# First group's stacked rows projected by TensorE from repeated weight columns, first maxima's load issued by ScalarE

### What is the reference?

```python
# attention over 16 batches: C = 256 channels, T = 512 positions, 16 heads of 16
Q, K, V = (einsum('oc,bct->bto', W, x) for W in (Wq, Wk, Wv))       # per head [512, 16]
att = einsum('bhqd,bhkd->bhqk', Q, K) / sqrt(16) + b
att = softmax(att * m + (1 - m) * -1e30)                            # m: mask over k
y = einsum('bhqk,bhkd->bhqd', att, V)                               # back to [16, 256, 512]
# feed-forward with ternary weights (groups of 64), hidden 2048
gate, up = split(einsum('bsd,hd->bsh', y, ternary(w_gate_up)))
h = silu(gate) * up
return x + einsum('bsh,dh->bsd', rms_norm(h), ternary(w_proj))
```

### Which lines change?

The weight columns of group 0's heads are copied, 48 rows' worth repeated per head, into `parts` (leading part by ScalarE, rest by GpSimd). TensorE projects with them, so that each result bank has the rows of two heads already at their stacked places, and VectorE writes them to `qk_even` with a sign column that picks the leading part or the rest for each row. The ordinary projections follow, with other banks, and still go through DRAM for groups 1 to 3. Batch 0's rests and the filling of `vx` move from VectorE to GpSimd, the bias steps on VectorE move ahead of the weights' rests, SyncE's loads of group 0's rows go, all bias loads come ahead of the stores, and the load of group 0's maxima is issued by ScalarE instead of SyncE.

```diff
+        def wide(part, side, k):
+
+            return parts[:, part, side, GH * HALF * k:GH * HALF * k + GH * HALF]
+
+        def wide_of(part, side, k):
+            return wide(part, side, k).rearrange("p (h r d) -> p h r d", r=HALF // DH, d=DH)
+
+        def wide_from(weight, side, k):
+            cols = weight[:, side, k, 0:GH * DH].rearrange("p (h d) -> p h d", d=DH)
+            return cols.unsqueeze(2).broadcast_to([P, GH, HALF // DH, DH])
+
...
-            store_first(0, 1)
-            store_first(2, 2)
             sp.wait_ge(bias_stored, 16)
-            load_bias(0, 0, 0)
+            for g in range(NG):
+                load_bias(0, 0, g)
+            for n, i in enumerate((0, 2, 1, 3)):
+                store_first(i, n + 1)
             sp.wait_ge(first_out[0], 32)
-            load_side(0, 0, 0)
+            load_side(0, 0, 1)
             sp.wait_ge(first_out[2], 32)
-            load_side(0, 1, 0)
-            store_first(1, 3)
-            store_first(3, 4)
-            load_bias(0, 0, 1)
-            load_side(0, 0, 1)
             load_side(0, 1, 1)
-            load_bias(0, 0, 2)
-            load_bias(0, 0, 3)
             for i in (1, 3):
                 sp.wait_ge(first_out[i], 32)
             for g in (2, 3):
...
+            def first_rest(n, i):
+                pool.wait_ge(first_lead, n + 1)
+                if i < 2:
+                    pool.wait_ge(first_copied, i + 1)
+                pool.tensor_tensor(first_l[i], first_f[i], first_h[i], ALU.subtract).then_inc(first_split, 1)
+
             split_x(0)
+            for side in range(2):
+                pool.wait_ge(wt_split, side + 1)
+                for k in range(CT):
+                    pool.tensor_copy(wide_of(1, side, k), wide_from(w_l, side, k)).then_inc(wide_split, 1)
+            pool.memset(vx[:, :, :, :, DH:2 * DH], 0.0).then_inc(v_fill, 1)
+            pool.wait_ge(v_fill, 1)
+            pool.memset(vx[:, :, :, :, DH:DH + 1], 1.0).then_inc(v_fill, 1)
+            for n, i in enumerate((0, 2, 1, 3)):
+                first_rest(n, i)
...
+                if i < 2:
+                    act.wait_ge(wt_lead, i + 1)
+                    for k in range(CT):
+                        act.activation(wide_of(0, i, k), wide_from(w_h, i, k), ACT.Copy).then_inc(wide_lead, 1)
...
+            for pair in range(GP):
+                act.wait_ge(direct_ready, pair + 1)
+                act.activation(direct_h[2 * pair], ring[2 * pair][:, :], ACT.Copy).then_inc(direct_lead, 1)
+            for pair in range(GP):
+                act.wait_ge(direct_scaled, pair + 1)
+                act.activation(direct_h[2 * pair + 1], direct_f[pair], ACT.Copy).then_inc(direct_lead, 1)
+            first_bank = (ring[4], ring[6], ring[5], av_ps)
             for n, i in enumerate((0, 2, 1, 3)):
                 if i < 2:
                     act.wait_ge(qk_ready, n + 1)
-                    act.activation(first_h[i], ring[i][:, :], ACT.Copy).then_inc(first_lead, 1)
-                    act.activation(first_f[i], ring[i][:, :], ACT.Copy).then_inc(first_copied, 1)
+                    act.activation(first_h[i], first_bank[i][:, :], ACT.Copy).then_inc(first_lead, 1)
+                    act.activation(first_f[i], first_bank[i][:, :], ACT.Copy).then_inc(first_copied, 1)
                 else:
                     act.wait_ge(k_copied, n // 2 + 1)
                     act.activation(first_h[i], first_f[i], ACT.Copy).then_inc(first_lead, 1)
...
+                    if batch == 0 and unit - 2 in turns and turns[unit - 2] == ("max", 0):
+                        load_max(act, 0, 0, 0)
...
-            rest_of_w(0)
+            dve.memset(sgn[:, :], 0.0).then_inc(sgn_step, 1)
+            dve.wait_ge(sgn_step, 1)
+            for odd in range(2):
+                dve.memset(sgn[HALF * odd:HALF * odd + 2 * DH, 0:1], -1.0).then_inc(sgn_step, 1)
+                dve.memset(sgn[HALF * odd + 2 * DH:HALF * odd + 3 * DH, 1:2], -1.0).then_inc(sgn_step, 1)
+            dve.wait_ge(sgn_step, 5)
+            for odd in range(2):
+                dve.memset(sgn[HALF * odd:HALF * odd + DH, 0:1], 0.0).then_inc(sgn_step, 1)
...
+            for i in range(3):
+                rest_of_w(i)
...
-            for n, i in ((1, 2), (3, 3)):
-                dve.wait_ge(qk_ready, n + 1)
-                dve.wait_ge(mask_in[0], 16)
-                dve.scalar_tensor_tensor(out=first_f[i], in0=ring[i][:, :], scalar=SCALE, in1=mask_b[:, 0, :],
-                                         op0=ALU.mult, op1=ALU.mult).then_inc(k_copied, 1)
-                first_rest(n - 1, i - 2)
-                first_rest(n, i)
-            dve.memset(vx[:, :, :, :, DH:2 * DH], 0.0).then_inc(v_fill, 1)
-            dve.wait_ge(v_fill, 1)
-            dve.memset(vx[:, :, :, :, DH:DH + 1], 1.0).then_inc(v_fill, 1)
+            def scale_first(out, bank, sem):
+                dve.scalar_tensor_tensor(out=out, in0=bank[:, :], scalar=SCALE, in1=mask_b[:, 0, :],
+                                         op0=ALU.mult, op1=ALU.mult).then_inc(sem, 1)
+
+            def direct_rows(pair, side, exact):
+
+                dve.wait_ge(direct_lead, GP * side + pair + 1)
+                for odd in range(2):
+                    rows = slice(HALF * odd, HALF * odd + ROW_BIAS)
+                    dve.scalar_tensor_tensor(out=qk[0][rows, side, pair, :], in0=direct_h[2 * pair + side][rows].bitcast(F32),
+                                             scalar=sgn[rows, side:side + 1], in1=exact[rows], op0=ALU.mult,
+                                             op1=ALU.add).then_inc(direct_done, 1)
+
+            dve.wait_ge(sgn_step, 7)
+            dve.wait_ge(mask_in[0], 16)
+            for pair in range(GP):
+                direct_rows(pair, 0, ring[2 * pair])
+            for pair in range(GP):
+                dve.wait_ge(direct_ready, GP + pair + 1)
+                scale_first(direct_f[pair], ring[2 * pair + 1], direct_scaled)
+            for pair in range(GP):
+                direct_rows(pair, 1, direct_f[pair])
+            dve.wait_ge(qk_ready, 2)
+            scale_first(first_f[2], ring[5], k_copied)
+            dve.wait_ge(qk_ready, 4)
+            scale_first(first_f[3], av_ps, k_copied)
...
+            def project_direct(pair, side, bank):
+
+                passes = [(part, xp, k) for k in range(CT) for part, xp in ((0, xh), (0, xl), (1, xh))]
+                for n, (part, xp, k) in enumerate(passes):
+                    last = pe.matmul(bank[:, :], wide(part, side, k)[:, P * pair:P * pair + P], xp[:, k, :],
+                                     start=(n == 0), stop=(n == len(passes) - 1))
+                last.then_inc(direct_ready, 1)
+
+            pe.wait_ge(x_split, CT)
+            for side in range(2):
+                pe.wait_ge(wide_lead, CT * side + CT)
+                pe.wait_ge(wide_split, CT * side + CT)
+                for pair in range(GP):
+                    project_direct(pair, side, ring[2 * pair + side])
             pe.wait_ge(wt_split, 3)
+            for i, bank in ((0, ring[4]), (2, ring[5]), (1, ring[6]), (3, av_ps)):
+                project_qk(0, i, bank)
+            pe.wait_ge(first_copied, 1)
             project_v(0, ring[4])
+            pe.wait_ge(k_copied, 1)
             project_v(1, ring[5])
-            pe.wait_ge(first_copied, 2)
-            pe.wait_ge(k_copied, 2)
-            pe.wait_ge(v_copied, 4)
 
             def step(batch, half, par, st, turns, exp, av, with_max, first=False):
...
-                    wait(pe, qkx_in[par][st], 16 * LOADS * (half + 1))
+                    wait(pe, qkx_in[par][st], 16 * LOADS * (half + 1) - (16 * (LOADS - 2) if par == 0 and st == 0 else 0))
...
+                    if first and st == 0 and j % TT == 0:
+                        pe.wait_ge(direct_done, 2 * GP + 2 + j // 2)
```

More of the change, by code:

```diff
@@ L63 @@
 TURN_UNIT = {turn: unit for unit, turn in TURNS.items()}
+FIRST_IN = [("direct", 0, 0), ("direct", 0, 1), ("direct", 1, 0), ("direct", 1, 1), ("v", 0), ("v", 1), ("tile", 1)]
 def happens(batch, what):
@@ L76, in place_banks @@
 def place_banks():
-    holder, bank_of, before = [None] * RING, {}, {}
+    holder, bank_of, before = [(0, what) for what in FIRST_IN], {}, {}
     for batch in range(NB + 1):
@@ L147, in attention @@
         rsum = sb("rsum", [P, 2, NH])
+        sgn = sb("sgn", [P, 2])
         y_s = at("y_s", [P, TT, C], F32, 92)
+        direct_h = [av_s[:, n, :].bitcast(F32R) for n in range(2 * GP)]
+        direct_f = [y_s[:, 2 * pair:2 * pair + 2, :].rearrange("p a c -> p (a c)") for pair in range(GP)]
         wf = at("wf", [P, CHUNKS, T], F32, 12)
@@ L190, in attention @@
         qkx_in = [[sem(f"qkx_in{par}_{g}") for g in range(NG)] for par in range(2)]
+        sgn_step = sem("sgn_step")
+        wide_lead = sem("wide_lead")
+        wide_split = sem("wide_split")
+        direct_ready = sem("direct_ready")
+        direct_scaled = sem("direct_scaled")
+        direct_lead = sem("direct_lead")
```

(48 more changed lines are left out.)

### What did one profiled run look like?

How to read it: one execution, slowest core, us unless ns; L and a number is a source line. 1 busy time by engine, 2 the same in 40 slices (tenths; PEclk the granted TensorE clock), 3 DMA queues, 4 the chain that set the end, 5 groups by cost and what they waited for, 6 DMA issues and landing times. The chain is left out here.

```text
span 1607.8 us, 24697 instructions
## 1 busy us (share of the span) xinstructions
PE 1562.0 (97%) x8332; PEld 971.4 (60%) x8332; DVE 1002.2 (62%) x1709; ACT 947.0 (59%) x1858; POOL 672.4 (42%) x696
## 2 busy tenths in 40 slices
PE   5899999999999999999999899999999999999998
PEld 4444444444444444444443688888888888888886
DVE  5888898899888988898899522323232322222242
ACT  2587778777877787778788543333333433333332
POOL 2544654465446544554435332424232332323222
PEclk8799999999999999999999999999999999999999
DMA  6555544564456445645475200201010010201010
GB/s 187 154 152 156 164 134 138 156 175 131 139 149 176 135 139 148 179 127 145 126 183 126 77 27 27 79 1 54 26 52 26 27 51 0 78 0 52 0 53 27
DMA packets 126872, 159.79 MB, mean 99 GB/s; under 512 B 39312, under 2 KB 64656, under 8 KB 126768
## 3 DMA queue, kind: packets, MB, share of 16 engines
q1 hardware_dynamic: 126224, 157.44, 34.9%
q10 hardware_dynamic: 544, 1.05, 0.2%
HBM read 94.14 MB, written 56.69 MB: 94 GB/s over the span
## 5 line engine op out<-in xcount | busy, mean ns | idle before, releaser
L637 DVE TENSOR_REDUCE neg_max<-ring 128x1 f32<-128x512 f32 x1024 | 648.1, 684 | 88.1 <-PE ring L833 88.0
L532 ACT ACTIVATE probs<-ring 128x512 f32<-128x512 f32 x1024 | 558.0, 597 | 160.6 <-PE ring L806 155.7
L982 POOL TENSOR_TENSOR ssq<-ssq,sq 128x512 f32<-128x512 f32 x119 | 166.6, 1400 | 443.2 <-ACT sq L1032 443.2
L1080 DVE TENSOR_TENSOR h<-up_ps,silu 128x512 f32<-128x512 f32 x128 | 88.6, 692 | 404.1 <-PE up_ps L1166 326.0
L843 PE MATMUL av_ps<-probs,vx 128*32 128x512 f32 x2048 | 274.5, 608 | 2.3 <-ACT probs L532 2.3
L1030 ACT ACTIVATE hh<-h 128x512 fp32r<-128x512 f32 x128 | 81.0, 633 | 249.5 <-DVE h L1080 249.5
L833 PE MATMUL ring<-qk_even 50*128 50x512 f32 x512 | 198.2, 475 | 13.2 <-DMA qk_even<-parts_d 10.6
L833 PE MATMUL ring<-qk_odd 50*128 50x512 f32 x512 | 199.2, 457 | 3.7 <-DVE neg_max L637 0.9
L1166 PE MATMUL gate_ps<-yh,wgu 128*128 128x512 f32 x512 | 199.3, 389 | 2.3 <-PEq L111 2.3
L1166 PE MATMUL gate_ps<-yl,wgu 128*128 128x512 f32 x512 | 199.2, 389 | 0.0
L1166 PE MATMUL up_ps<-yh,wgu 128*128 128x512 f32 x512 | 199.2, 389 | 0.0
(11 more groups left out here) (104 smaller groups left out, 2220.2 us busy)
## 6 DMA issues: line engine op xcount, KB each, us to landing
parts_d<-parts SPq DMA_DIRECT2D x116, 256.0 KB
qk_even<-parts_d SPq DMA_DIRECT2D x128, 128.0 KB
qk_odd<-parts_d SPq DMA_DIRECT2D x128, 128.0 KB
xs<-in_x_dram SPq DMA_DIRECT2D x16, 512.0 KB, 3.8
wf<-in_L_ffn_w_gate_up_dram SPq DMA_DIRECT2D x32, 256.0 KB, 2.8
qk_even<-parts_d SPq DMA_DIRECT2D x128, 64.0 KB
qk_odd<-parts_d SPq DMA_DIRECT2D x128, 64.0 KB
y_d<-y_s SPq DMA_DIRECT2D x16, 512.0 KB, 3.9
```

The lines of the kernel that those rows point to most:

```text
L532: act.activation(probs[:, k, 2 * half + odd, :], bank[:, :], ACT.Exp).then_inc(exp_done, 1)
L637: dve.tensor_reduce(out=neg_max[:, par, c:c + 1], in_=bank[:, :], axis=AX.X, op=ALU.max, negate=True).then_inc(max_done, 1)
L982: pool.tensor_tensor(ssq[:, par, :], ssq[:, par, :], sq[:, f % 2, :], ALU.add).then_inc(ssq_done, 1)
L1080: dve.tensor_tensor(h[:, f % 2, :], up_ps[f % 2][:, :], silu[:, f % 2, :], ALU.mult).then_inc(h_done, 1)
```

### What were the times without the change?

| | |
|---|---|
| median of 3 runs | 1613.72 us (1609.16 to 1615.21) |
| the profiled execution's own time | 1609.68 us |
| its span | 1607.8 us |
| TensorE matmuls, busy share | 97% (1562.0 us) |
| VectorE, ScalarE, GpSimd | 62%, 59%, 42% |
| mean granted TensorE clock | 0.989 |
| row maxima on VectorE (L637) | 1024, 684 ns each |
| exponentials on ScalarE (L532) | 1024, 597 ns each |

### What did the forecast say?

Latency bounds the kernel where the change acts: group 0's earlier start and most of group 2's wait give 7 to 7.5 us, the stretch 60 to 70 another 1 to 2; 1613.7 - 8.5 = 1605 us, range 1598 to 1612.

### Faster or slower?

New time over old: 1.0034, so close to no change.

The changed kernel takes 1616.94 us (median of 17 runs, 1613.45 to 1622.63) beside 1611.33 us for the kernel before on the same chips (17 runs, 1608.66 to 1615.45). The ratio is 1.0034, with a 95% interval of 1.0024 to 1.0043: the change costs about 5.5 us, where 8.5 us less was forecast. The profiled execution took 1613.45 us (span 1611.7), which is the fastest of the 17, so that its trace shows 3.9 us of the difference. The forecast counted from 1613.7 us, a median of three runs, 2.4 us above the 1611.33 of the kernel before here.

A forecast was written before the change was run, and what follows sets the result against it.

The forecast's parts named there:

- TensorE stands idle for 8.89 us until group 0's rows are back: Between first projections and group 0: TensorE idle from 19.5 to 28.39 us, awaiting rows stored to DRAM; the change removes this.
- 24 matmuls at 0.23 us are 5.5 us, from a start 1 us later: First projections: 24 added matmuls cost 5.5 us after a start about 1 us later, ending near 25.5 to 26 us.
- Group 0 starts 2.5 to 3 us earlier, and VectorE carries this forward: Groups 0 to 2: group 0 gains 2.5 to 3 us, VectorE passes it on, group 2 could start near 46 us.
- Most of the 4.59 us at group 2 goes too: Group 2: ScalarE issues the maxima's load near 40 us, removing most of TensorE's 4.59 us wait; together 7 to 7.5 us.
- The stretch 60 to 70 may shrink: From 60 to 70 us, TensorE busy throughout at granted clock 0.68: may shrink by 1 to 2 us if kept busier.
- From there on TensorE is saturated, so a shift reaches the end nearly whole: After the stretch 60 to 70 us: TensorE is saturated, so nearly all of the 8.5 us gain reaches the end.
- The strongest way to the other side: Groups 1 and 2: GpSimd's late split and later stores cost 8 us beyond the gain, 1622 us; slower by over 0.5%: 0.05.

### Why was the prediction wrong?

The forecast was 1605 us and faster; the kernel takes 1616.94 beside 1611.33, slower by 0.34%. The main cause is the place of the direct projection, that is, of the 24 matmuls that make group 0's stacked rows without the round trip through DRAM. It stands ahead of the ordinary q and k projections, and these feed the rows of groups 1 to 3, which still go through DRAM: the first of them left at 25.83 us instead of 15.27, behind a stretch (18 to 25 us) in which the DMA engines moved 9 GB/s instead of 191. With the ordinary projections first, the bias rows loaded between the stores, and all of the direct projection kept, the kernel took 1611.14 us beside 1612.66 of the kernel before, 0.9991 as a ratio against the 1.0034 of the change. These two kernels differ in the order on several engines, not on TensorE alone. Two pieces were tried by themselves in the changed kernel and gave nothing: VectorE's rests of the q and k weights ahead of its bias steps (ratio 1.0031), and the loads of group 1's rows ahead of the last two stores (1.0033). How much each of the others gives was not tried.

- "TensorE stands idle for 8.89 us until group 0's rows are back": true, but the prediction took the hole for empty. In it the DMA engines carried rows, and GpSimd split the next x, from 19.64 to 23.49 us. The change filled the hole. That split stands behind the v projection, which now ends near 29.7 us instead of 19.5, and behind GpSimd's new rests; it began at 31.54, and TensorE waited 3.97 us for it.
- "24 matmuls at 0.23 us are 5.5 us, from a start 1 us later": both terms were too small. The start was 3.6 us later (13.26 against 9.67), since VectorE did six bias steps before the weights' rests and the first of them waited for its input until 7.85 us; and up to about 18.5 us the matmuls started 0.43 us apart, so that the 24 took 8.1 us (13.26 to 21.39). The projections ended near 29.7 us, not 25.5 to 26.
- "Group 0 starts 2.5 to 3 us earlier, and VectorE carries this forward": this is the step that failed. Group 0 started 1.4 us later, but mending that alone is worth nothing: with the weights' rests first, group 0 began at 26.79 us, 1.6 us earlier than in the kernel before, and the time stayed at 1617.56 (ratio 1.0031). After group 0 it is not VectorE that paces but the split of the next x and the rows of groups 1 and 2, whose delay stood in the sum at nothing: TensorE waited 3.97 us for the one and 2.96 for the rows of group 1. With group 1's loads moved ahead of two stores its wait went, and group 2 waited 3.06 us in its place (1618.74 us).
- "Most of the 4.59 us at group 2 goes too": right by itself. With the load's move alone the kernel took 1609.75 us beside 1612.93, and the wait fell to 0.59. It does not add to the rest: with the direct projection and the load still on SyncE the time was 1617.99 beside 1612.93, a ratio of 1.0026 that the noise does not part from the changed kernel's 1.0034. There the maxima's load held a weight load at group 2 for 0.45 us only, and so the move had little to take away.
- "The stretch 60 to 70 may shrink": in the changed kernel it did not; the granted clock there was 0.67 after 0.68. It was 0.88 with the load's move alone and 0.91 with the order mended, but 0.60 in the same kernel with all the bias rows loaded behind the stores; what decides this is not shown.
- "From there on TensorE is saturated, so a shift reaches the end nearly whole": this holds only from about 100 us on, and though the change itself lies in the first 60 us, its outcome is settled between 60 and 100. The changed kernel is 1.6 us late at the start of batch 1, 3.2 us late at 100 us and 3.3 us late at 800. Between 60 and 100 us SyncE's queue is a second path of nearly the same length. From 64 to 91 us it issues almost without a gap in the kernel with the order mended, and the maxima of batch 0's last group stand behind loads of rows and the stores of quantized weights: ready at 81.4 us, issued at 88.43. In the kernel before the same load is issued at 89.77 us, and TensorE does not wait for it; in the changed kernel it is issued at 93.60, 3.83 us later, and TensorE waits 0.96 us. Five of the kernels show a wait of 0.63 to 0.97 us for this load, and in each of them TensorE at 100 us is as late against the kernel before as this load, less 0.6 us: 3.22 us for 3.83 in the changed kernel, 4.82 for 5.42 with group 0's load back on SyncE, 2.72 for 3.32 with the rests first, 4.24 for 4.85 with group 1's loads ahead of two stores, and with the load's move alone 1.25 us early for 0.65. So a gain of TensorE alone does not get past this load. With the order mended batch 1 began 4.4 us early, TensorE waited 2.06 us for the load, ran at a granted clock of 0.54 from 94 to 96 us, and 0.4 us were left at 96.
- The strongest way to the other side that the prediction named, GpSimd's late split and the later stores starving groups 1 and 2 by 8 us more than is gained (1622 us), was the right mechanism, and larger than what came (5.5 us). The measured 0.34% lies within the 0.5% to which the prediction gave 0.45; but its range ended at 1612 us, and its sum left this mechanism out.

The early load is issued by another engine, and no issue got shorter by it: with only this part of the change, the four issues took 3.12 us on ScalarE, beside 2.78 on SyncE before, but began at 42.42 instead of 47.87 us. The Trainium skill says in DMA: Bandwidth & Descriptors, section "Issuing engines are not separate DMA queues", that transfers started by different engines run on the same 16 DMA engines, that only the time of the initiating sequencer is saved, and that this is usually small beside the transfer. That the engines are shared no run here tests. The traces agree that the sequencer's time is what is saved, but here it is not small: in the kernel before SyncE issued loads of rows until 47.82 us while the maxima were ready at 42.7, and with the move TensorE's wait fell by 4.0 us.

The trace is the fastest of the changed kernel's runs. Of the 5.6 us between the medians it shows 3.9, and where the rest arises in the slower runs stays open.

### What carries over to other kernels?

Before filling an idle stretch of one engine, list what the others do in it: here it hid a transfer series and a split that the next stages needed, and work put in front of their sources delayed them by 10 us. In this kernel the work for the first consumer did better behind the work that feeds the longer path, and that consumer did not even begin later: group 0 at 25.21 us instead of 29.79, and a ratio of 0.9991 against 1.0034. Even so, the removed round trip has not been shown to gain anything, and moving the one load was the only part of the change that did (0.9979). A gain at the start is only as large as the slack of the next path, and a DMA queue issued in order by one engine is such a path: compare when its data were ready with when it was issued. Whether moving batch 0's later maxima loads off SyncE too would let the early start through was not tried.

### What did the runs show of the hardware?

- At the start TensorE ran its matmuls of 128x512 0.43 us apart from 13.26 to about 18.5 us, after 2.88 us of idleness, and 0.23 us apart after that. We read the first as the 1.2 GHz level and the second as the 2.4 GHz one: in the kernel before, from 54 to 58 us, the granted clock was 0.50 and the starts were 0.43 apart too (54.49, 54.92, 55.34). The granted clock of the windows says 1.00 for 10 to 20 us, so there the spacing has to be read. In the kernel before, without that idleness, the first projections were also 0.42 to 0.43 apart (10.27 to 11.54), so the changed kernel paid this pace for longer but not for the first time. The Trainium skill, TensorE: Matmul & The Clock Gate, section "What's actually happening", describes the slow level as the default that activity lifts; the spacing in both traces agrees.
- VectorE's writes of 48 of 128 partitions took 0.74 to 0.76 us each where its operation on 128 partitions and as many columns takes 0.69. One of them, with both operands in SBUF, ran from 24.68 us beside GpSimd's subtraction (24.18 to 25.80): it took 1.67 us, and the subtraction 1.62 instead of 1.29. With the order mended, one took 0.99 us beside a GpSimd copy that took 0.95 instead of 0.61. In the changed kernel the other three, all begun while GpSimd was at rest, took 0.74 to 0.75.
- SyncE's issues of the rows' loads take 0.42 to 0.43 us each where nothing holds them up, and up to 1.67 us (at 39.81 us in the kernel before, in a stretch in which the DMA engines were busy for 0.7 to 0.8). Four loads of maxima, 4 KB each, take 2.66 us to issue, at 89.77 us in the kernel before.
